# A state space layer on one core: the work at the change of sequence put at other places between TensorE's products

## The chip, the cores and the metric

One core of one Trainium2 chip. The metric is the device time of one execution in microseconds. The program is one launch of six layers; the change is in the first of them, the state space layer.

## What is computed

The input is 8 sequences (b) of 256 rows by 512. The layer projects each row to x, z, B, C (32 heads of 64) and one rate per head, runs a decaying state over the rows, gates, normalises over all 2048 columns, projects back and closes with a residual layer norm:

```python
zxbca = x @ W_in.T
x_t, z_t, b_t, c_t, a_log = split(zxbca)
decay = exp(-exp(a_log))
states = states * decay + x_t[..., None] * b_t[:, None, :]      # per row, per head
y = einsum(states, c_t) + x_t * D
y = y * silu(z_t)
y = (y - mean(y)) * rsqrt(var(y) + EPS) * gamma + beta
x = layernorm(x + y @ W_out.T)
```

## The kernel before, in words

The recurrence is done as products within a sequence: with run the running sum of the rates, the output is (C B^T, weighted by the exponential of differences of run) times x. Two heads make a pair; a sequence has 16 pairs (`PAIRS`), and the layer goes through 8 x 16 of them. Matrices are kept as two bfloat16 parts (`_hi`, `_lo`), so a product is three matmuls (`split_matmul`, lines 128 to 133: all of them show as L131).

The engines have a program each, written out by hand, and meet at semaphores only. `sequences` (line 401) sets the order of all of them; each engine passes its own `head`, `tail` and the rest. `head` is called with `behind`, which it calls in its middle, so that the tail of the pair before runs inside the head of the next.

- TensorE, `head` (519 to 562): B and C products into bc_ps; x, then z products into xz_ps; `start()`; the spread run into e_ps; `behind()`; then g_ps. `tail` (564 to 579): out_project of the pair before into acc_ps, then the y products.
- VectorE, `head` (615 to 643): bc_lo, xv_lo, the gate, `start()`, four exponent steps (decay), `behind()`, mix, dx. `tail`: y_raw and y.
- ScalarE: the `_hi` halves, tanh, the exponential (592), the square. GpSimd: ys_lo, the sums of y and of its square, mixs_lo (723 to 739).
- SyncE (446 to 458) stores res and loads x_sb and res.

What comes once in a sequence stands at the change. Ahead of the last tail of a sequence `turn` (462, VectorE 654) transposes the next x by TensorE into bc_ps and xz_ps, and ScalarE and VectorE split it into xt_hi and xt_lo. `rates` (474, 659) makes the rates and, in seven steps on VectorE, the running sum and its three bfloat16 parts. In pair 0 `begin` (495, 682) transposes run into y_ps and keeps it as run_col. In pair 1 `stats` (483, 672) sums y and its square over partitions into a corner of e_ps, and VectorE reads them. After pair 1 comes `close_inner` (688), after pair 2 `close_outer` (701): the moments of the layer norm, a power on GpSimd (745) and the two row operations that store res. `zero` (504) clears acc_ps at pair 1.

The first sequence and the last are written out apart from the loop over those between.

Of the kernel before, what the change touches and what calls it, by code (L numbers as in the profile page):

```python
# [16 lines left out]
NT = L // P  # L17
# [321 lines left out]
def ssm_layer(k, x_in, x_out):  # L339
# [11 lines left out]
    with ExitStack() as local:  # L351
# [46 lines left out]
        RUN_STEPS, LN_STEPS = 7, 4 + MOMENT_STEPS  # L398
        nothing = lambda *a: None

        def sequences(eng, head, tail, turn=nothing, rates=nothing, begin=nothing, ready=nothing, end=nothing, stats=nothing, close=(nothing, nothing)):

            def sequence(b, first, last):
                it = b * PAIRS

                def end_last():
                    ready(b)
                    if not first:  # L410
                        tail(it - 1, PAIRS - 1, 1)

                def begin_next():
                    if not last:
                        turn(b + 1)
                    tail(it + PAIRS - 2, PAIRS - 2, 0)
                head(it, 0, 0, end_last, lambda: begin(b))
                head(it + 1, 1, 1, lambda: tail(it, 0, 0), nothing if first else lambda: stats(b - 1))
                if not first:
                    close[0](b - 1)  # L420
                head(it + 2, 2, 0, lambda: tail(it + 1, 1, 1), nothing)
                if not first:
                    close[1](b - 1)
                head(it + 3, 3, 1, lambda: tail(it + 2, 2, 0), nothing)
                with eng.Fori(2, PAIRS // 2 - 1) as i:
                    for u in range(2):
                        j = 2 * i + u
                        head(it + j, j, u, lambda: tail(it + j - 1, j - 1, 1 - u), nothing)
                head(it + PAIRS - 2, PAIRS - 2, 0, lambda: tail(it + PAIRS - 3, PAIRS - 3, 1), nothing)
                head(it + PAIRS - 1, PAIRS - 1, 1, begin_next, nothing)  # L430
                if not last:
                    rates(b + 1)
            turn(0)
            rates(0)
            sequence(0, True, False)
            with eng.Fori(1, B - 1) as b:
                sequence(b, False, False)
            sequence(B - 1, False, True)
            tail(B * PAIRS - 1, PAIRS - 1, 1)
            end()  # L440
            stats(B - 1)
            close[0](B - 1)
            close[1](B - 1)

        @block.sync
        def _(sp):
# [14 lines left out]
        def _(pe):  # L461
# [11 lines left out]

            def rates(b):

                pe.wait_ge(xt_lo, 2 * (b + 1))
                pe.wait_ge(exponent_done, b * PAIRS)
                for t in range(KT):
                    last = split_matmul(pe, rate_ps, [w[:, t, A0:PROJ] for w in k.win], [x[:, t, :] for x in xt],
                                        t == 0, t == KT - 1, check=False)  # L480
                last.then_inc(rate_done, 1)
# [12 lines left out]

            def begin(b):

                pe.wait_ge(run_steps, RUN_STEPS * (b + 1))
                if not (isinstance(b, int) and b == 0):
                    pe.wait_ge(y_raw_done, b * PAIRS - 1)
                for i in range(NT):  # L500
                    last = pe.transpose(run_ps[:, i * P:(i + 1) * P], run[:, i * P:(i + 1) * P], k.ident[:])
                last.then_inc(run_turned, 1)

            def zero():

                for i in range(NT):
                    pe.matmul(acc_ps[:, i * DM:(i + 1) * DM], k.zeros_b[:], k.wout[0][:, 0, :], start=True, stop=False,
                              skip_group_check=True)

            def out_project(it, j):  # L510
                pe.wait_ge(y_hi, it + 1)
                pe.wait_ge(y_lo, it + 1)
                for i in range(NT):
                    last = split_matmul(pe, acc_ps[:, i * DM:(i + 1) * DM], [x[:, i * P:(i + 1) * P] for x in ys],
                                        [w[:, bass.ds(j, 1), :].rearrange("p o n -> p (o n)") for w in k.wout],
                                        False, True, check=False)
                last.then_inc(out_done, 1)

            def head(it, j, par, behind, start):

                pe.wait_ge(bc_lo, it)
                for n, col0 in enumerate((B0, C0)):
# [9 lines left out]
                for i in range(NT):  # L532
                    for t in range(KT):
                        split_matmul(pe, xz_ps[:, i * P:(i + 1) * P], [x[:, t, i * P:(i + 1) * P] for x in xt],
                                     [w[:, t, bass.ds(j * P, P)] for w in k.win], i + t == 0, t == KT - 1, check=False)
                for t in range(KT):
                    last = split_matmul(pe, xz_ps[:, L:2 * L], [w[:, t, bass.ds(Z0 + j * P, P)] for w in k.win],
                                        [x[:, t, :] for x in xt], False, t == KT - 1, check=False)
# [22 lines left out]
                                         start=False, stop=(u == 1), skip_group_check=True)  # L561
                last.then_inc(g_done, 1)

            def tail(it, j, par):
                if isinstance(j, int) and j == 1:
                    pe.wait_ge(acc_read, NT * ((it - 1) // PAIRS))
                    zero()
                if not (isinstance(it, int) and it == 0):
                    out_project(it - 1, (j - 1) % PAIRS if isinstance(j, int) else j - 1)

                pe.wait_ge(y_raw_done, it)
                pe.wait_ge(mix_hi, it + 1)
                pe.wait_ge(mix_lo, it + 1)
                for i, (lo, hi) in enumerate(((0, L), (L, EW))):
                    for n, (u, v) in enumerate(PARTS):
                        for h, r in enumerate(own):
                            last = pe.matmul(y_ps[r, i * P:L], xv[par][u][:, i, r], mixs[v][:, h, lo:hi], start=(i + n == 0),
                                             stop=(i == 1 and n == len(PARTS) - 1), skip_group_check=True)
                last.then_inc(y_done, 1)
# [2 lines left out]

        @block.scalar
        def _(act):
            def head(it, j, par, behind, start):
                act.wait_ge(bc_done, it + 1)
                act.copy(bc[0][:], flat(bc_ps[:])).then_inc(bc_hi, 1)  # L587
                act.wait_ge(xz_done, it + 1)
                act.copy(xv[par][0][:], flat(xz_ps[:, 0:L])).then_inc(xv_hi, 1)  # L589
                act.activation(th[:], xz_ps[:, L:2 * L], ACT.Tanh, scale=0.5).then_inc(th_done, 1)  # L590
                act.wait_ge(exponent_done, it + 1)
                act.activation(decay[:], decay[:], ACT.Exp, scale=-1.0).then_inc(decay_done, 1)  # L592
                behind()
                act.wait_ge(mix_done, it + 1)
                act.copy(mixs[0][:], mix[:]).then_inc(mix_hi, 1)  # L595

            def tail(it, j, par):
                act.wait_ge(y_gated, it + 1)
                act.copy(ys[0][:], y[:]).then_inc(y_hi, 1)  # L599
                act.wait_ge(sq_sum_done, it)  # L600
                act.activation(sq[:], y[:], ACT.Square).then_inc(sq_done, 1)
# [10 lines left out]

        @block.vector
        def _(dve):
            def head(it, j, par, behind, start):
                dve.wait_ge(bc_hi, it + 1)
                dve.tensor_tensor(bc[1][:], flat(bc_ps[:]), bc[0][:], ALU.subtract).then_inc(bc_lo, 1)  # L617
                dve.wait_ge(th_done, it + 1)
                dve.tensor_tensor(xv[par][1][:], flat(xz_ps[:, 0:L]), xv[par][0][:], ALU.subtract).then_inc(xv_lo, 1)  # L619

# [21 lines left out]
                    dve.wait_ge(y_raw_done, it - 1)  # L642
                dve.tensor_scalar(dx[par][:], g_v[:, :, EW:512], cols(k.d_col, j), None, ALU.mult).then_inc(dx_done, 1)

            def tail(it, j, par):
                dve.wait_ge(y_done, it + 1)
                dve.wait_ge(dx_done, it + 1)
                dve.tensor_tensor(y_raw[:], y_ps[:, 0:L], dx[par][:].rearrange("p i c -> p (i c)"), ALU.add).then_inc(y_raw_done, 1)
# [49 lines left out]
                    dve.scalar_tensor_tensor(res[:, i, :], acc[i], rstd[:, 0, i:i + 1], res[:, i, :], ALU.mult,  # L698
                                             ALU.add).then_inc(acc_read, 1)

            def close_outer(b):

                dve.wait_ge(acc_read, NT * (b + 1))
                step = Steps(dve, ln_steps, LN_STEPS * b + 4)
                layernorm_moments(dve, step, res, bn, mv)
                assert step.n + 4 == LN_STEPS
                dve.tensor_scalar(var[:, 1, :], mv[:, 1, :], LN_EPS, None, ALU.add).then_inc(var_ready, 1)
                dve.wait_ge(rstd_ready, 2 * b + 2)
                for i in range(NT):
                    dve.tensor_scalar(res[:, i, :], res[:, i, :], mv[:, 0, i:i + 1], rstd[:, 1, i:i + 1], ALU.subtract,  # L710
# [1 line left out]

            dve.memset(run[:], 0.0).then_inc(zeroed, 1)
            dve.wait_ge(zeroed, 1)
            sequences(dve, head, tail, turn, rates, begin, stats=stats, close=(close_inner, close_outer))

        @block.gpsimd
        def _(pool):
            def head(it, j, par, behind, start):
                start()  # L720
                behind()
                pool.wait_ge(mix_hi, it + 1)
                pool.tensor_tensor(mixs[1][:], mix[:], mixs[0][:], ALU.subtract).then_inc(mix_lo, 1)  # L723

            def tail(it, j, par):
                first, no = isinstance(j, int) and j == 0, k.zeros_b[:, 0:1].to_broadcast([P, L])
                pool.wait_ge(y_hi, it + 1)
                pool.tensor_tensor(ys[1][:], y[:], ys[0][:], ALU.subtract).then_inc(y_lo, 1)  # L728
# [17 lines left out]
                pool.wait_ge(var_ready, 2 * b + n + 1)  # L746
                pool.tensor_tensor(rstd[:, n, :], var[:, n, :], k.neg_half[:, 0:NT], ALU.pow).then_inc(rstd_ready, 1)

            sequences(pool, head, tail, stats=lambda b: (root(b, 0), bias(b)), close=(nothing, lambda b: root(b, 1)))

# [1748 lines left out]
```

## Time and profile before

| | |
|---|---|
| runs | 2742.22, 2742.61, 2743.2 us; median 2742.61 |
| profiled execution | 2745.25 us, its span 2743.5 us, mean granted clock 0.857 |
| busy of the span | PE 2039.8 us (74%), DVE 1812.7 (66%), ACT 1181.2 (43%), POOL 927.6 (34%) |
| the state space layer | about 120 to 1290 us of the span |

PE is TensorE's matmuls, PEld its weight loads, DVE VectorE, ACT ScalarE, POOL GpSimd. Times in rows are from the start of the span. Each row of the order of time has its start, its length, the engine, the line, the operation with what it writes and reads and, in brackets, how long the engine idled before it and what ended that. Matmuls overlap, so the cost of one is the distance to the start of the next and not its length.

### The profile page before, as it was taken

The numbers are of one execution on the slowest core, as the hardware profiler recorded it, in microseconds if no ns is written. First come the engines' busy times: TensorE is split into PE (matmuls) and PEld (weight loads), VectorE is DVE, ScalarE is ACT, GpSimd is POOL, SyncE is SP. The second block draws the span as 40 slices with busy tenths as digits, with TensorE's granted clock in tenths as the row PEclk, the third lists the DMA queues.
The fourth block names the chain that finished last, engine by engine and source line by source line (L and its number), as shares of the span: only waits on it lengthen the run. The fifth ranks groups of instructions, "written<-read, shape, count | busy, mean of one in ns | idle before, by whom it ended". The sixth has DMA issues, their size and how long they took to land. (4 is left out here: it accounts for less than half of the span.)

```text
span 2743.5 us, 53195 instructions
## 1 busy us (share of the span) xinstructions
PE 2039.8 (74%) x17914; PEld 1454.7 (53%) x17914; DVE 1812.7 (66%) x3678; ACT 1181.2 (43%) x2804; POOL 927.6 (34%) x816
## 2 busy tenths in 40 slices
PE   4699999999999999995763579989984222119970
PEld 4587777778787878784321245555542112104530
DVE  6556656575757575764786847777774999963434
ACT  3444443434343434342443237666662544413432
POOL 0044444444444444444221201111212465642226
PEclk8799999999999999998886689989986555559995
DMA  4400000000000000001421310001002143313335
GB/s 186 175 1 1 24 0 23 0 23 0 23 0 23 0 23 0 8 9 62 156 93 69 115 47 9 24 25 46 16 16 78 55 63 84 77 62 104 116 111 191
DMA packets 76369, 146.51 MB, mean 53 GB/s; under 512 B 7511, under 2 KB 17024, under 8 KB 75488
## 3 DMA queue, kind: packets, MB, share of 16 engines
q1 hardware_dynamic: 69520, 126.46, 14.1%
q0 software_dynamic: 6736, 18.66, 2.3%
q8 instruction: 58, 0.95, 0.1%
q14 instruction: 55, 0.45, 0.1%
HBM read 109.60 MB, written 35.49 MB: 53 GB/s over the span
## 5 line engine op out<-in xcount | busy, mean ns | idle before, releaser
L728 POOL TENSOR_TENSOR ys_lo<-y,ys_hi 128x256 bf16<-128x256 f32 x128 | 86.0, 672 | 610.0 <-ACT ys_hi L599 610.0
L131 PE MATMUL bc_ps<-xt_hi,win_hi 128*128 128x256 bf16 x1024 | 279.8, 273 | 0.0
L131 PE MATMUL bc_ps<-xt_lo,win_hi 128*128 128x256 bf16 x1024 | 279.7, 273 | 0.0
L131 PE MATMUL bc_ps<-xt_hi,win_lo 128*128 128x256 bf16 x1024 | 279.6, 273 | 0.0
L723 POOL TENSOR_TENSOR mixs_lo<-mix,mixs_hi 128x768 bf16<-128x768 f32 x128 | 211.0, 1648 | 135.7 <-ACT mixs_hi L595 135.7
L592 ACT ACTIVATE decay<-decay 128x768 f32<-128x768 f32 x128 | 108.2, 845 | 297.3 <-DVE decay L632 297.3
L619 DVE TENSOR_TENSOR xv_lo<-xz_ps,xv_hi 128x256 bf16<-128x256 f32 x128 | 54.2, 423 | 216.4 <-ACT th L590 216.4
L617 DVE TENSOR_TENSOR bc_lo<-bc_ps,bc_hi 128x512 bf16<-128x512 f32 x128 | 88.4, 691 | 138.2 <-ACT bc_hi L587 134.9
L131 PE MATMUL xz_ps<-win_lo,xt_hi 128*128 (+1 forms) x1024 | 178.2, 219 | 0.0
L131 PE MATMUL xz_ps<-win_hi,xt_hi 128*128 (+1 forms) x1024 | 178.2, 219 | 0.0
L131 PE MATMUL xz_ps<-win_hi,xt_lo 128*128 (+1 forms) x1024 | 178.1, 219 | 0.0
L632 DVE SCALAR_TENSOR_TENSOR decay<-e_ps,run_col,far 128x256 f32<-128x256 f32 (+1 forms) x512 | 177.6, 409 | 0.3
L1571 DVE TENSOR_REDUCE at_neg_top<-at_s_ps 128x2 f32<-128x512 f32 (+1 forms) x192 | 123.4, 684 | 62.7 <-PE at_s_ps L1417 59.8
L589 ACT CAST xv_hi<-xz_ps 128x256 bf16<-128x256 f32 x128 | 47.6, 372 | 260.5 <-PE xz_ps L131 260.5
L131 PE MATMUL xz_ps<-xt_hi,win_hi 128*128 128x256 bf16 x512 | 139.7, 273 | 0.0
L131 PE MATMUL xz_ps<-xt_lo,win_hi 128*128 128x256 bf16 x512 | 139.7, 273 | 0.0
L131 PE MATMUL xz_ps<-xt_hi,win_lo 128*128 128x256 bf16 x512 | 139.6, 273 | 0.0
L640 DVE TENSOR_TENSOR mix<-g_ps,decay 128x768 f32<-128x768 f32 x128 | 122.4, 957 | 20.1 <-ACT decay L592 18.8
L1681 POOL TENSOR_TENSOR at_rms<-at_ms,neg_half 128x16 f32<-128x16 f32 x16 | 48.9, 3058 | 235.3 <-DVE at_ms L1607 235.3
L595 ACT CAST mixs_hi<-mix 128x768 bf16<-128x768 f32 x128 | 106.5, 832 | 48.8 <-DVE mix L640 46.8
L1413 PE MATMUL at_s_ps<-at_keys,at_q 32*128 32x512 f32 (+1 forms) x512 | 118.8, 563 | 2.1 <-ACT at_prob_first L1507 1.2
L1507 ACT ACTIVATE at_prob_last<-at_s_ps,at_neg_top 128x256 f32<-128x256 f32 x256 | 118.3, 484 | 0.8
(480 smaller groups left out, 6669.5 us busy)
## 6 DMA issues: line engine op xcount, KB each, us to landing
in_rows<-in_L_attn_W_in_dram SPq DMA_DIRECT2D x16, 1024.0 KB, 5.3
expert_rows<-mo_y SPq DMA_DIRECT2D x39, 256.0 KB, 2.0
out_rows<-in_L_attn_W_out_dram SPq DMA_DIRECT2D x4, 1024.0 KB, 11.4
x_sb<-in_x_dram SPq DMA_DIRECT2D x8, 512.0 KB, 4.5
res<-in_x_dram SPq DMA_DIRECT2D x8, 512.0 KB, 3.8
x_scratch<-res SPq DMA_DIRECT2D x8, 512.0 KB, 2.8
cx_x<-x_scratch SPq DMA_DIRECT2D x8, 512.0 KB, 5.5
cx_c<-in_ctx_dram SPq DMA_DIRECT2D x8, 512.0 KB, 6.3
```

Source lines behind the costliest of these rows:

```text
L131: last = pe.matmul(out, lhs[i], rhs[j], start=start and n == 0, stop=stop and n == len(PARTS) - 1, skip_group_check=not check)
L592: act.activation(decay[:], decay[:], ACT.Exp, scale=-1.0).then_inc(decay_done, 1)
L595: act.copy(mixs[0][:], mix[:]).then_inc(mix_hi, 1)
L617: dve.tensor_tensor(bc[1][:], flat(bc_ps[:]), bc[0][:], ALU.subtract).then_inc(bc_lo, 1)
L619: dve.tensor_tensor(xv[par][1][:], flat(xz_ps[:, 0:L]), xv[par][0][:], ALU.subtract).then_inc(xv_lo, 1)
L632: last = dve.scalar_tensor_tensor(decay[:, h, lo:hi], e_ps[:, h * L + i * P:(h + 1) * L], r_s, k.far[:, 0:hi - lo], ALU.subtract, ALU.max)
L640: dve.tensor_tensor(mix[:], g_v[:, :, 0:EW], decay[:], ALU.mult).then_inc(mix_done, 1)
L723: pool.tensor_tensor(mixs[1][:], mix[:], mixs[0][:], ALU.subtract).then_inc(mix_lo, 1)
L728: pool.tensor_tensor(ys[1][:], y[:], ys[0][:], ALU.subtract).then_inc(y_lo, 1)
L1413: pe.matmul(ps[:, g * width:(g + 1) * width], q[par][rs, m, i * P:(i + 1) * P], keys[par][rs, m, :, 0:(i + 1) * P], start=(g == 0), stop=F ...
L1507: last = act.activation(prob[i][p % 4][:, h, r, :], ps[:, c0:c0 + w], ACT.Exp, bias=neg_top[p % 4][:, col], accum_out=total[r][par][:, p, ...
L1571: dve.tensor_reduce(neg_top[p % 4][:, 4 * i + 2 * h:4 * i + 2 * h + len(parts)], ps[:].rearrange("p (g c) -> p g c", c=w), AX.X, ALU.max, ...
```

## The change

Each move is made in `sequences` or in one engine's part. On TensorE out_project goes ahead of the turn (last tail but one of a sequence) and ahead of the wait for run_col (last tail): `tail` takes `before_y`, called between out_project and the y products. VectorE's and ScalarE's tails call it first, which keeps their order. The rates wait for each half of xt_lo apart. `begin` transposes run after the second of the seven steps and waits for the rest behind the transposes. The statistics go from the end of pair 1's x and z products to between them (`halfway`); on VectorE from behind the gate to behind bc_lo. `zero` is dropped, and pair 0's out_project starts the sum. `close_outer` is cut in two: `moments` stays after pair 2, the row operations go after pair 3.

```diff
-        def sequences(eng, head, tail, ..., close=(nothing, nothing)):
+        def sequences(eng, head, tail, ..., close=(nothing, nothing, nothing)):
...
                 def end_last():
-                    ready(b)
-                    if not first:
-                        tail(it - 1, PAIRS - 1, 1)
+                    if first:
+                        ready(b)
+                    else:
+                        tail(it - 1, PAIRS - 1, 1, lambda: ready(b))
 
                 def begin_next():
-                    if not last:
-                        turn(b + 1)
-                    tail(it + PAIRS - 2, PAIRS - 2, 0)
+                    tail(it + PAIRS - 2, PAIRS - 2, 0, nothing if last else lambda: turn(b + 1))
                 head(it, 0, 0, end_last, lambda: begin(b))
-                head(it + 1, 1, 1, lambda: tail(it, 0, 0), nothing if first else lambda: stats(b - 1))
+                head(it + 1, 1, 1, lambda: tail(it, 0, 0), nothing, nothing if first else lambda: stats(b - 1))
...
                 head(it + 3, 3, 1, lambda: tail(it + 2, 2, 0), nothing)
+                if not first:
+                    close[2](b - 1)
...
             def rates(b):
-                pe.wait_ge(xt_lo, 2 * (b + 1))
                 pe.wait_ge(exponent_done, b * PAIRS)
                 for t in range(KT):
+                    if t % 2 == 0:
+                        pe.wait_ge(xt_lo, 2 * b + t // 2 + 1)
...
             def begin(b):
-                pe.wait_ge(run_steps, RUN_STEPS * (b + 1))
+                pe.wait_ge(run_steps, RUN_STEPS * b + 2)
...
                 last.then_inc(run_turned, 1)
-
-            def zero():
...
+                pe.wait_ge(run_steps, RUN_STEPS * (b + 1))
 
             def out_project(it, j):
+                first = isinstance(j, int) and j == 0
...
-                                        False, True, check=False)
+                                        first, True, check=False)
...
                                      [w[:, t, bass.ds(j * P, P)] for w in k.win], i + t == 0, t == KT - 1, check=False)
+                halfway()
                 for t in range(KT):
...
-            def tail(it, j, par):
+            def tail(it, j, par, before_y=nothing):
                 if isinstance(j, int) and j == 1:
                     pe.wait_ge(acc_read, NT * ((it - 1) // PAIRS))
-                    zero()
                 if not (isinstance(it, int) and it == 0):
                     out_project(it - 1, (j - 1) % PAIRS if isinstance(j, int) else j - 1)
+                before_y()
...
                 dve.tensor_tensor(bc[1][:], flat(bc_ps[:]), bc[0][:], ALU.subtract).then_inc(bc_lo, 1)
+                halfway()
                 dve.wait_ge(th_done, it + 1)
...
-            def close_outer(b):
+            def moments(b):
...
                 dve.tensor_scalar(var[:, 1, :], mv[:, 1, :], LN_EPS, None, ALU.add).then_inc(var_ready, 1)
+
+            def close_outer(b):
                 dve.wait_ge(rstd_ready, 2 * b + 2)
```

The calls of `sequences` pass VectorE's `close` as (close_inner, moments, close_outer) and GpSimd's as (nothing, its second power, nothing). GpSimd's `head` calls `halfway` and then `start`, both at its front.

## Rows read from the trace of the kernel before

**Rows 1.** Stretches: from 136 to 1265 us, busy us of each engine, granted clock.

```profile
136.00:1265.00 1129.00, 1091.81 (x12414) 881.21 (x12412) 715.98 (x1608) 464.06 (x908) 485.35 (x526) 1.00 0.03 10
```

**Rows 2.** Order of time, PE: first B product of pairs 15, 0, 1, 2, 4, 5.

```profile
540.89 0.27 PE L131 MATMUL bc_ps<-xt_hi,win_hi 128*128 128x256 bf16 x1
...
553.25 0.28 PE L131 MATMUL bc_ps<-xt_hi,win_hi 128*128 128x256 bf16 x1
...
564.06 0.27 PE L131 MATMUL bc_ps<-xt_hi,win_hi 128*128 128x256 bf16 x1
...
574.17 0.27 PE L131 MATMUL bc_ps<-xt_hi,win_hi 128*128 128x256 bf16 x1
...
592.59 0.27 PE L131 MATMUL bc_ps<-xt_hi,win_hi 128*128 128x256 bf16 x1
...
600.92 0.27 PE L131 MATMUL bc_ps<-xt_hi,win_hi 128*128 128x256 bf16 x1
```

**Rows 3.** Waits, 125 to 1275 us: who for whom, total us, times, longest.

```profile
PE bc_ps L470 <- DVE gate L623: 9.8, 7, 1.4
...
PE g_ps L556 <- DVE xv_lo L619: 9.3, 8, 1.3
PE acc_ps L131 <- DVE run_col L685: 8.6, 7, 1.3
...
PE e_ps L544 <- DVE st L676: 5.7, 7, 0.8
...
PE y_ps L501 <- DVE run L669: 3.7, 7, 0.5
...
PE e_ps L131 <- DVE xt_lo L657: 1.4, 1, 1.4
```

**Rows 4.** Order of time, PE, pairs 15 and 0: turn, out_project, y, rates, out_project.

```profile
547.95 0.63 PE L470 MATMUL bc_ps<-ident,x_sb 128*128 128x128 f32 x4 [1.41 <-DVE gate L623]
...
548.86 0.38 PE L131 MATMUL acc_ps<-wout_hi,ys_hi 128*128 128x512 bf16 x1
...
550.24 0.30 PE L577 MATMUL y_ps<-mixs_hi,xv_hi 128*64 128x256 bf16 x2
...
551.84 0.28 PE L131 MATMUL e_ps<-xt_hi,win_hi 128*32 128x256 bf16 x1
...
561.21 0.39 PE L131 MATMUL acc_ps<-wout_hi,ys_hi 128*128 128x512 bf16 x1 [1.32 <-DVE run_col L685]
```

**Rows 5.** Order of time, DVE, the same boundary.

```profile
547.39 0.41 DVE L623 SCALAR_TENSOR_TENSOR gate<-th,xz_ps 128x256 f32<-128x256 f32 x1
...
550.49 0.69 DVE L657 TENSOR_TENSOR xt_lo<-bc_ps,xt_hi 128x512 bf16<-128x512 f32 x1 [1.38 <-ACT xt_hi L606]
551.10 0.68 DVE L657 TENSOR_TENSOR xt_lo<-xz_ps,xt_hi 128x512 bf16<-128x512 f32 x1
...
558.68 0.42 DVE L669 TENSOR_TENSOR run<-rate,run_mid 32x256 bf16<-32x256 f32 x1
```

**Rows 6.** Order of time, POOL, DVE and PE: last sum, statistics, e of pair 1.

```profile
566.05 0.72 POOL L739 TENSOR_TENSOR y_sq<-y_sq,sq 128x256 f32<-128x256 f32 x1
...
570.89 0.15 DVE L676 TENSOR_SCALAR st<-e_ps 128x4 f32<-128x4 f32 x1
...
571.10 0.28 PE L544 MATMUL e_ps<-run,sel 96*128 96x256 bf16 x1 [0.82 <-DVE st L676]
```

**Rows 7.** DVE after pair 2 in time; then line 53: shortest, median, longest ns.

```profile
588.58 0.17 DVE L707 TENSOR_SCALAR var<-mv 128x2 f32<-128x2 f32 x1
...
589.57 1.00 DVE L710 TENSOR_SCALAR res<-res,mv,rstd 128x512 f32<-128x512 f32 x2 [0.82 <-POOL rstd L747]
...
L53 DVE TENSOR_TENSOR mv<-bn x8: 163/1292/1292, 297.8 to 1284.1; 128x2 f32<-128x2 f32 x8
```

**Rows 8.** Line 664, the scan: shortest, median and longest ns of eight.

```profile
L664 DVE TENSOR_TENSOR_SCAN run<-ones,rate x8: 679/2013/2016, 128.6 to 1128.8; 32x256 f32<-32x256 f32 x8
```

**Rows 9.** Stretches: 416 to 420 us, in the boundary before; columns as in rows 1.

```profile
416.00:420.00 4.00, 3.71 (x22) 1.57 (x24) 1.65 (x7) 0.84 (x1) 0.00 (x0) 0.57 0.00 0
```

More of the change, by code:

```diff
@@ L399, in ssm_layer, with sequences @@
         nothing = lambda *a: None
-        def sequences(eng, head, tail, turn=nothing, rates=nothing, begin=nothing, ready=nothing, end=nothing, stats=nothing, close=(nothing, nothing)):
+        def sequences(eng, head, tail, turn=nothing, rates=nothing, begin=nothing, ready=nothing, end=nothing, stats=nothing, close=(nothing, nothing, nothing)):
             def sequence(b, first, last):
@@ L441, in sequences @@
             stats(B - 1)
-            close[0](B - 1)
-            close[1](B - 1)
+            for part in close:
+                part(B - 1)
         @block.sync
@@ L502, in begin @@
                 last.then_inc(run_turned, 1)
-            def zero():
-                for i in range(NT):
-                    pe.matmul(acc_ps[:, i * DM:(i + 1) * DM], k.zeros_b[:], k.wout[0][:, 0, :], start=True, stop=False,
-                              skip_group_check=True)
+                pe.wait_ge(run_steps, RUN_STEPS * (b + 1))
             def out_project(it, j):
+                first = isinstance(j, int) and j == 0
                 pe.wait_ge(y_hi, it + 1)
@@ L515, in out_project, with head @@
                                         [w[:, bass.ds(j, 1), :].rearrange("p o n -> p (o n)") for w in k.wout],
-                                        False, True, check=False)
+                                        first, True, check=False)
                 last.then_inc(out_done, 1)
-            def head(it, j, par, behind, start):
+            def head(it, j, par, behind, start, halfway=nothing):
                 pe.wait_ge(bc_lo, it)
@@ L584, in _, with head @@
         def _(act):
-            def head(it, j, par, behind, start):
+            def head(it, j, par, behind, start, halfway=nothing):
                 act.wait_ge(bc_done, it + 1)
@@ L595, in head, with tail @@
                 act.copy(mixs[0][:], mix[:]).then_inc(mix_hi, 1)
-            def tail(it, j, par):
+            def tail(it, j, par, before_y=nothing):
+                before_y()
                 act.wait_ge(y_gated, it + 1)
@@ L614, in _, with head @@
         def _(dve):
-            def head(it, j, par, behind, start):
+            def head(it, j, par, behind, start, halfway=nothing):
                 dve.wait_ge(bc_hi, it + 1)
                 dve.tensor_tensor(bc[1][:], flat(bc_ps[:]), bc[0][:], ALU.subtract).then_inc(bc_lo, 1)
+                halfway()
                 dve.wait_ge(th_done, it + 1)
@@ L643, in head, with tail @@
                 dve.tensor_scalar(dx[par][:], g_v[:, :, EW:512], cols(k.d_col, j), None, ALU.mult).then_inc(dx_done, 1)
-            def tail(it, j, par):
+            def tail(it, j, par, before_y=nothing):
+                before_y()
                 dve.wait_ge(y_done, it + 1)
@@ L714, in _, with head @@
             dve.wait_ge(zeroed, 1)
-            sequences(dve, head, tail, turn, rates, begin, stats=stats, close=(close_inner, close_outer))
+            sequences(dve, head, tail, turn, rates, begin, stats=stats, close=(close_inner, moments, close_outer))
         @block.gpsimd
         def _(pool):
-            def head(it, j, par, behind, start):
+            def head(it, j, par, behind, start, halfway=nothing):
+                halfway()
                 start()
@@ L723, in head, with tail @@
                 pool.tensor_tensor(mixs[1][:], mix[:], mixs[0][:], ALU.subtract).then_inc(mix_lo, 1)
-            def tail(it, j, par):
+            def tail(it, j, par, before_y=nothing):
                 first, no = isinstance(j, int) and j == 0, k.zeros_b[:, 0:1].to_broadcast([P, L])
@@ L747, in root @@
                 pool.tensor_tensor(rstd[:, n, :], var[:, n, :], k.neg_half[:, 0:NT], ALU.pow).then_inc(rstd_ready, 1)
-            sequences(pool, head, tail, stats=lambda b: (root(b, 0), bias(b)), close=(nothing, lambda b: root(b, 1)))
+            sequences(pool, head, tail, stats=lambda b: (root(b, 0), bias(b)), close=(nothing, lambda b: root(b, 1), nothing))
 HEADS, HD = 16, 16
```

## The prediction, made before the changed kernel had run

> **What bounds the kernel now.** First the busy times of each engine over the state space layer [rows 1]: of 1129 us, TensorE is busy for 1091.81 and VectorE for 715.98, with ScalarE and GpSimd under 490. So TensorE sets this layer's time, and only what fills its gaps, or shortens its own work, can help. Next, where the gaps lie: the start of each pair's first product on TensorE [rows 2]. Inside a sequence the starts are 8.33 us apart (592.59 to 600.92). Around the change of sequence they are 12.36 (pair 15), 10.81 (pair 0), 10.11 (pair 1), and 18.42 for pairs 2 and 3 together. Against 8.33 each, a boundary costs 4.03 + 2.48 + 1.78 + 1.76 = 10.05 us, and there are seven: 70 us, 2.6% of the kernel. The waits view [rows 3] then names the gaps that end on another engine's work, in totals over seven or eight waits: 9.8 us for the gate ahead of the turning of x (1.4 each), 3.7 for the running sums, 8.6 for run_col, 5.7 for the statistics being read, 9.3 for xv_lo in pair 3. The rest of the 10 us is TensorE's own work there (turns, rates, statistics, zeroing).
>
> The yardstick: rows 1 to 9 come from a profiled execution of 2745.25 us (span 2743.5 and 1.75 around it), which stands 2.64 above the median of 2742.61. I work in differences and take them off the median.
>
> **From pair 15 to pair 0: out_project goes ahead of the turn and of run_col.** In the rows the turn waits until 547.95 for the gate; the six products of out_project run after it, from 548.86 to 550.24, so they cost 1.38 [rows 4]. Moved ahead of the turn, they fill that wait of 1.41, and the turn starts at 547.95 as before, since the gate ends at 547.39 + 0.41 = 547.80 [rows 5]. The y products then start at 548.86. But what follows is not TensorE's: ScalarE's exponential of pair 15 stands ahead of its copies of x, for which VectorE waits 1.38, and xt_lo's two halves end at 551.18 and 551.78 [rows 5]. None of this moves, because ScalarE and VectorE keep their order (their tails call the turn first, as before). With each half waited for where it is needed, rates start at about 551.24 instead of 551.84 [rows 4], so 0.60 is gained for the moment. It is lost again: VectorE goes through y, mix, the rate and the scan in its old order, and the last running sum still ends at 558.68 + 0.42 = 559.10 [rows 5], then bc_lo, xv_lo, the gate and run_col, which still releases TensorE at 561.21 [rows 4]. The transposes moved ahead of the last five steps take their 0.27 off a stretch that ends at the same point, so I cost that part at nothing: its cover is VectorE's chain, and without it it would be worth those 0.27. What is gained in all is what stands after 561.21: before, out_project, y and g ran there up to 564.06; now out_project (1.38, and 0.02 of switching) has been done while run_col was made. **1.40 per boundary.** Bounds: nothing, if VectorE's chain gets later by as much; 1.41 + 0.54 + 1.32 = 3.27, if all three waits vanished. I take 1.40, as the chain keeps its order. New waits are left: about 0.7 ahead of rates, 0.9 ahead of e, 0.5 ahead of y.
>
> **Pair 1: statistics between the x and the z products.** Now they take 1.78 [rows 2], of which 0.82 is the wait for VectorE to read them [rows 6]: it is late since it first does xv_lo and the gate. In the new place VectorE comes from bc_lo and has nothing to do until the z products are done, so the read follows at once: 0.06 to notice, 0.15 to read, 0.06 back (571.04 to 571.10) [rows 6]. 0.96 + 0.27 leaves 1.23, so **0.55 per boundary**. Behind the waiting instruction stand the z products, and ScalarE's xv_hi waits for those; behind VectorE's wait stands xv_lo, which needs them too. The sums on GpSimd end at 566.05 + 0.72 = 566.77 now [rows 6], and the statistics start at 571.10 - 1.78 = 569.32, 5.26 after the pair; in the new place they start the twelve z products earlier (1.4, as the twelve of rates from 551.84 to 553.25) in a pair that starts 1.40 earlier, at about 566.5. The y products from which the sums come are also done 1.40 earlier, of which VectorE passes on what its decay leaves, so the sums should be there by some tenths; where not, pair 1 gives those back. The power and the bias on GpSimd follow 1.5 earlier and leave its tail in place. Bounds: nothing gained, if VectorE is still late; at most 0.82.
>
> **Pair 2: zeroing dropped.** The two 512-column products cost 2 x 0.22, by 1.38 for six [rows 4]: **0.44**, and the first product now starts the sum at the same price. The wait for acc_read moves up against it by 0.4 and is just met (about 0.2 left); nothing else hangs on it.
>
> **Pair 3: normalisation after the moments moved one pair on.** VectorE finishes the moments at 588.75, waits 0.82 for GpSimd's power and runs two row operations, until 590.57 [rows 7]; only then bc_lo and xv_lo, for which TensorE waits 1.32 [rows 2, 3]. bc_lo can now start 1.82 earlier. The due time also comes 0.44 earlier without the zeroing, so 1.32 + 0.44 = 1.76 must be made up: it is, by 0.06. **1.32 per boundary**, bounds 0 and 1.32. The 1.00 of row operations lands behind pair 3's dx, in VectorE's free time: (1129 - 716) over some 127 pairs is 3.2 a pair [rows 1]. The store of a sequence leaves SyncE about 3 us later and the loads queued behind it also; they are not wanted before the next change, some 100 us on (12 x 8.33).
>
> **Sum.** 7 x (1.40 + 0.55 + 0.44 + 1.32) = 26.0; the zeroing of the first sequence, 0.44; at the layer's start the wait for xt_lo (1.4 in rows 3) is split; that is worth 0.7 at most, one half of xt_lo, and I take 0.4, as TensorE is still at its low clock there. That is 26.8. In one boundary the granted clock averaged 0.57 over 4 us, which is 1.2 GHz for most of it [rows 9]: 3.71 busy, at full clock some 2.1, so 1.6 lost. It came behind the waits of 0.54 and 1.32 of that boundary; with less idle there I expect it gone. 28.4 in all: 2745.25 becomes 2716.9, and the median 2742.61 becomes **2714.2**.
>
> **The rivals.**
> *VectorE stays late behind the moments.* The row operations now run beside GpSimd's long stretch of ys_lo, sums and mixs_lo, not beside its idle time. A two-input operation of two elements took 1.29 beside that work and 0.16 without [rows 7]. If each of the two row operations and the moments is held like that by 1.13, pair 3 and pair 4 give back the 1.32: 2714.2 + 7 x 1.32 = 2723.4. Against it: 3.2 of slack in each pair. The Trainium skill (SBUF — State Buffer, Who interferes with whom) has a rule that speaks for this: VectorE in a two-port mode, a tensor_scalar among them, and GpSimd share a port pair that one of them holds for a whole instruction; the two durations agree with it. 14%.
> *The chain between the sequences shortens too.* The scan takes 2.01 in seven cases and 0.68 in one [rows 8]. Were it free of its hold, the 1.33 would come off the stretch that I take as fixed: 7 x 1.33 = 9.3, 2704.9. Nothing on VectorE or GpSimd moves ahead of it, so 7%.
> *The waits only change places.* If the new waits ahead of e and y grow by what out_project frees, and the read of the statistics is as late as now, 7 x 1.95 = 13.7 goes: 2727.9. The fixed order on VectorE speaks against it. 8%.
> *The clock (the one on the slower side).* TensorE would then idle in more, shorter places: 0.7, 0.9, 0.5 at each change. A stretch at 1.2 GHz costs 1.6 [rows 9]. It happened once in seven boundaries before. If one came at every boundary, 7 x 1.6 = 11.2 goes: 2725.4, 5%. Slower than before by over 0.2% only from some 22 of them, over three at each boundary: 2714.2 + 22 x 1.6 = 2749.4. Against it: 2.5 us of idle (0.2 + 0.7 + 0.9 + 0.5 + 0.3) in place of 5.4 (1.41 + 0.54 + 1.32 + 0.82 + 1.32). 2%.
>
> **How the numbers follow.** Forecast 64%, by itself 2711 to 2718 (the 0.06 of margin in pair 3, the low clock once or twice, the start). With the rivals up to 2723.4 and part of the fast one, 2708 to 2723 holds about 8 in 10. About 0.2%, 5.5 us, is what a measurement of this kernel can tell from no change. All cases but the far clock end are over that, so faster 0.95; within it 0.03, for mixtures of the last two; slower 0.02.
>
> **What would show it.** Starts of pairs around a change: 12.36 becomes 11.8, 10.81 becomes 10.0, 10.11 becomes 9.6, pairs 2 and 3 take 8.33 each (sum 6.3 over 8.33 in place of 10.05). The turn follows out_project without a wait over 0.3; y follows run_col; VectorE still goes from the gate of pair 15 to run_col in 13.8 us; e waits for the last running sum, not for the transposes. It is wrong if that stretch of 13.8 has changed, if pair 3 still waits for xv_lo, or if the read of the statistics still costs 0.8.

## The result, and the profile after

| | before | after |
|---|---|---|
| median (runs) | 2742.9 us (2742.22 to 2743.85, 4) | 2716.58 us (2714.87 to 2720.56, 4) |
| ratio, 95% interval | | 0.9906 [0.9889, 0.9923]: 26 us less |
| profiled execution, span | 2745.25, 2743.5 us | 2720.56, 2718.8 us |
| first B product to last out_project of the layer | 1148.5 us | 1121.3 us |

The last line, called the layer below, is the one to compare: it came out at 1121.3 in both profiles of the changed kernel, while what lies behind it took between 1464.3 and 1472.4 us over the twelve profiles of this study, with code there that is the same in all. One part of the layer spreads too. Its first pair begins while TensorE is still at 1.2 GHz (granted clock 0.50 just ahead of it) and takes 7.97 to 9.47 over the twelve profiles, at mean granted clocks from 0.99 down to 0.83 (8.74 at 0.90 before, 9.12 at 0.87 after). only_zero, which starts as the kernel before does, has 9.44. So a difference between two layers can hold up to 1.5 us that no edit explains; where it matters, the sum of the pairs at the seven boundaries is given beside it.

The starts of the first B product of pairs 15, 0, 1, 2, 3 and 4, in order of time on TensorE (they answer to [rows 2]):

```profile
533.50 0.27 PE L131 MATMUL bc_ps<-xt_hi,win_hi 128*128 128x256 bf16 x1
...
545.25 0.28 PE L131 MATMUL bc_ps<-xt_hi,win_hi 128*128 128x256 bf16 x1
...
555.27 0.27 PE L131 MATMUL bc_ps<-xt_hi,win_hi 128*128 128x256 bf16 x1
...
564.88 0.27 PE L131 MATMUL bc_ps<-xt_hi,win_hi 128*128 128x256 bf16 x1
...
573.21 0.27 PE L131 MATMUL bc_ps<-xt_hi,win_hi 128*128 128x256 bf16 x1
...
581.54 0.27 PE L131 MATMUL bc_ps<-xt_hi,win_hi 128*128 128x256 bf16 x1
```

Pair 15 takes 11.75 where it took 12.36, pair 0 10.02 for 10.81, pair 1 9.61 for 10.11, pairs 2 and 3 8.33 each for 18.42 together. Which waits are left on TensorE, by the waits view of 120 to 1260 us (who for whom, total us, times, longest):

```profile
PE e_ps L543 <- DVE run L671: 5.8, 7, 0.8
...
PE e_ps L131 <- DVE xt_lo L659: 5.5, 8, 0.8
...
PE y_ps L576 <- DVE run_col L687: 1.8, 5, 0.4
PE xz_ps L131 <- DVE st L678: 1.8, 7, 0.3
...
PE g_ps L555 <- DVE xv_lo L620: 0.6, 1, 0.6
```

The gate's 9.8 of [rows 3] is down to 0.11 each; xv_lo's 9.3 is 0.6, once, in the first sequence; the statistics cost 0.26 in place of 0.82 each; run_col 0.36 at five boundaries in place of 1.32, and nothing at the first and the last. In their place stand the wait of e for the last running sum (0.85 each) and that of rates for xt_lo (0.68). TensorE's rates, e and y over one boundary, in order of time (they answer to [rows 4]):

```profile
543.84 0.28 PE L131 MATMUL e_ps<-xt_hi,win_hi 128*32 128x256 bf16 x1 [0.68 <-DVE xt_lo L659]
...
551.77 0.39 PE L543 MATMUL e_ps<-run,sel 96*128 96x256 bf16 x2 [0.85 <-DVE run L671]
...
553.82 0.30 PE L576 MATMUL y_ps<-mixs_hi,xv_hi 128*64 128x256 bf16 x2 [0.36 <-DVE run_col L687]
```

VectorE's rows over the same boundary, in order of time, answer to [rows 5]:

```profile
540.00 0.41 DVE L624 SCALAR_TENSOR_TENSOR gate<-th,xz_ps 128x256 f32<-128x256 f32 x1
...
543.09 0.69 DVE L659 TENSOR_TENSOR xt_lo<-bc_ps,xt_hi 128x512 bf16<-128x512 f32 x1 [1.38 <-ACT xt_hi L606]
...
551.29 0.42 DVE L671 TENSOR_TENSOR run<-rate,run_mid 32x256 bf16<-32x256 f32 x1
...
553.55 0.22 DVE L687 COPY run_col<-y_ps 128x64 f32<-128x64 f32 x1
```

The gate starts at 540.00 and TensorE's y is released at 553.82: 13.82, as from 547.39 to 561.21 before. After pair 2 VectorE and then GpSimd show (they answer to [rows 7]):

```profile
579.28 0.17 DVE L709 TENSOR_SCALAR var<-mv 128x2 f32<-128x2 f32 x1
579.38 0.69 DVE L617 TENSOR_TENSOR bc_lo<-bc_ps,bc_hi 128x512 bf16<-128x512 f32 x1
...
584.27 1.59 DVE L714 TENSOR_SCALAR res<-res,mv,rstd 128x512 f32<-128x512 f32 x2
585.78 0.68 DVE L617 TENSOR_TENSOR bc_lo<-bc_ps,bc_hi 128x512 bf16<-128x512 f32 x1
587.70 0.42 DVE L620 TENSOR_TENSOR xv_lo<-xz_ps,xv_hi 128x256 bf16<-128x256 f32 x1 [1.24 <-ACT th L589]
```

```profile
583.98 0.73 POOL L739 TENSOR_TENSOR y_sum<-y_sum,y 128x256 f32<-128x256 f32 x1
584.66 0.91 POOL L744 TENSOR_TENSOR y_sq<-y_sq,sq 128x256 f32<-128x256 f32 x1
585.54 1.82 POOL L728 TENSOR_TENSOR mixs_lo<-mix,mixs_hi 128x768 bf16<-128x768 f32 x1
```

The row of 1.59 holds both row operations; apart they are:

```profile
584.27 0.72 DVE L714 TENSOR_SCALAR res<-res,mv,rstd 128x512 f32<-128x512 f32 x1
...
584.91 0.95 DVE L714 TENSOR_SCALAR res<-res,mv,rstd 128x512 f32<-128x512 f32 x1
```

bc_lo follows the moments at once. The two row operations, now beside GpSimd's work, take 1.59 instead of 1.00; but VectorE idles 1.24 ahead of the next xv_lo, so nothing waits for them.

### The profile page after: what moved, and what is told of

Read it like the earlier page. It is cut to its first block and busy times, and to the rows that moved or that the text cites. A ratio compares the mean times of both kernels' runs of the same rounds, so it can differ in the third digit from the quotient of the medians.

```text
span 2718.8 us, 53177 instructions
## 1 busy us (share of the span) xinstructions
PE 2038.4 (75%) x17898; PEld 1455.6 (54%) x17898; DVE 1811.0 (67%) x3678; ACT 1181.1 (43%) x2804; POOL 929.9 (34%) x816
```

## The experiments

Pairs are the distances between starts at a boundary inside the loop, of which there are five. At the first boundary and the last, pair 0 is shorter (10.45 and 10.44 before, 9.58 and 9.64 after): ahead of its bc_lo VectorE idles 0.2 there, and 0.57 where the loop goes back to its start. The layer is the stretch defined above; ratios are to the kernel before.

| kernel | pair 15 | 0 | 1 | 2 | 3 | layer | ratio [95%] |
|---|---|---|---|---|---|---|---|
| before | 12.36 | 10.81 | 10.11 | 8.77 | 9.65 | 1148.5 | |
| after | 11.76 | 10.01 | 9.60 | 8.33 | 8.33 | 1121.3 | 0.9906 [0.9889, 0.9923] |
| only_ahead | 12.36 | 9.41 | 10.11 | 8.77 | 9.65 | 1137.4 | 0.9968 [0.9958, 0.9978] |
| only_waits | 12.31 | 10.85 | 10.11 | 8.77 | 9.65 | 1148.8 | 1.0003 [0.9992, 1.0014] |
| only_zero | 12.36 | 10.81 | 10.12 | 8.33 | 10.09 | 1148.4 | 0.9995 [0.9982, 1.0008] |
| rows_back | 11.76 | 10.00 | 9.60 | 8.33 | 10.09 | 1133.8 | 0.9943 [0.9927, 0.9959] |
| stats_back | 11.76 | 10.01 | 10.11 | 8.33 | 8.33 | 1125.1 | 0.9919 [0.9895, 0.9942] |
| double_scan | 11.76 | 10.72 | 9.60 | 8.33 | 8.33 | 1126.6 | 0.9930 [0.9904, 0.9956] |
| free_scan | 11.76 | 8.67 | 9.60 | 8.33 | 8.33 | 1110.9 | 0.9884 [0.9865, 0.9903] |
| copies_only | 11.02 | 9.49 | 9.61 | 8.33 | 8.33 | 1110.9 | 0.9866 [0.9834, 0.9897] |
| copies_first | 11.02 | 8.57 | 9.61 | 8.33 | 8.33 | 1105.6 | 0.9846 [0.9824, 0.9868] |
| after_again | 11.76 | 10.01 | 9.61 | 8.33 | 8.33 | 1121.3 | 0.9911 [0.9885, 0.9937] |

**only_ahead**: the kernel before with the order of out_project alone.

```diff
-                    ready(b)
...
+                        tail(it - 1, PAIRS - 1, 1, lambda: ready(b))
...
+                    tail(it + PAIRS - 2, PAIRS - 2, 0, nothing if last else lambda: turn(b + 1))
```

> The kernel before with out_project alone put ahead of the turn and of run_col; rates and begin wait as before. Theory (VectorE's chain from the gate of pair 15 to run_col of pair 0 is fixed, and only what stands behind run_col gets shorter): 1.40 us at each of seven boundaries, 9.8 us less than before in all, so about 2733; starts of pairs around the change 12.36 -> about 11.8 or 12.0 and 10.81 -> about 10.0, pair 1 and pairs 2, 3 as before. Rival (the waits only change places): under 2 us less. Rival (all three waits go): 7 x 3.27 = 22.9 us less.

Measured: 12.36 and 9.41, so 1.40 a boundary, as the theory has it; at the first boundary and the last, where the wait for run_col was 0.97 and 1.03 before, it is 1.13 and 1.19. The split was off: pair 15 stays at 12.36, since rates still wait for both halves of xt_lo; all of it shows in pair 0.

**only_waits**: the kernel before with the divided waits alone.

```diff
-                pe.wait_ge(xt_lo, 2 * (b + 1))
+                    if t % 2 == 0:
+                        pe.wait_ge(xt_lo, 2 * b + t // 2 + 1)
...
+                pe.wait_ge(run_steps, RUN_STEPS * b + 2)
```

> The kernel before with only the two waits divided: rates wait for each half of xt_lo, and the transposes of run start after the second of seven steps. Theory (that stretch ends with VectorE's chain anyway): within 1 us of before; only the start of the layer can give some tenths. Rival (each divided wait pays its own length, 0.14 and 0.27 at each boundary): 2.9 us less than before.

Measured: pair 15 is 0.05 shorter and pair 0 0.04 longer; the ratio is 1.0003. TensorE's wait for run_col has grown from 1.32 to 1.88 instead. Dividing a wait whose end lies on another engine's chain moves it, and no more.

**only_zero**: the kernel before without `zero()`, out_project of pair 0 with `start=first`.

> The kernel before with the zeroing alone dropped (pair 0's out_project starts the sum). Theory (pair 3 waits for VectorE's normalisation, so a pair 2 that is 0.44 shorter only makes that wait 0.44 longer): starts of pairs 2 and 3 go from 8.77 and 9.65 to 8.33 and 10.09, nothing at seven boundaries, 0.44 in the first sequence alone; the time within 1 us of before. Rival (the dropped products count wherever they stood): 8 x 0.44 = 3.5 us less than before.

Measured: 0.44 off pair 2 and 0.44 onto pair 3. In the change the zeroing is worth its 0.44 only since the normalisation left pair 3.

**rows_back**: the changed kernel with the row operations behind the moments again.

```diff
                     close[1](b - 1)
+                    close[2](b - 1)
...
-                if not first:
-                    close[2](b - 1)
```

> The changed kernel with the two row operations of the layer norm put back behind the moments after pair 2. Theory (bc_lo must make up 1.32 and the 0.44 of the dropped zeroing): pairs 2 and 3 go from 8.33 each to 8.33 and about 10.1, 7 x 1.76 = 12.3 us more than the changed kernel, about 2728.9. Rival (the old stall of 1.32 alone returns): 9.2 more, 2725.8. Rival (the wait for GpSimd's power and the row operations cost nothing there): the same as the changed kernel.

Measured: pair 3 at 10.09, the layer 12.5 longer. The waits view of its layer, with what TensorE's g waits for:

```profile
PE g_ps L554 <- DVE xv_lo L619: 12.4, 8, 1.7
```

1.7 at each of the seven boundaries (the eighth wait, 0.6, is in the first sequence), where [rows 3] had 1.3: the 0.44 of the zeroing is in it.

**stats_back**: the changed kernel with `stats` as the start of pair 1 again, in place of halfway.

> The changed kernel with the statistics back behind the z products, where VectorE reads them after xv_lo and the gate. Theory (the read is late there by VectorE's two operations): pair 1 goes from 9.60 back to 10.11, TensorE waits 0.82 in place of 0.26 for the read, 7 x 0.51 = 3.6 us more than the changed kernel. Rival (a wait between two products of one pair costs as much as one behind them): the same as the changed kernel. Rival (VectorE's four small operations ahead of the exponent delay pair 1 further now): more than 10.11.

Measured: 10.11, and the layer 3.8 longer; e waits 5.7 for the statistics, seven times 0.8, as in [rows 3].

**double_scan**: the scan twice, the first uncounted.

```diff
+                dve.tensor_tensor_scan(run[0:H, :], ...).then_inc(rescanned, 1)
+                dve.wait_ge(rescanned, b + 1)
                 step(dve.tensor_tensor_scan(run[0:H, :], ...))
```

> The changed kernel with the scan done twice in each sequence (the first result is overwritten by the same one). Theory (VectorE's chain from the gate of pair 15 to run_col sets the boundary): the second scan runs free of GpSimd's mixs_lo and takes 0.68, with 0.03 of step, so pair 0 grows by 0.71 at seven boundaries, 5.0 us in the layer. Rival (TensorE's own work sets it): nothing, or less than 2 us. Rival (a longer wait also brings the low clock): 1.6 more at a boundary where the granted clock falls.

Measured: pair 0 at 10.72, 0.71 more; the layer 5.3 longer. The first and the second scan by line (shortest, median, longest ns):

```profile
L666 DVE TENSOR_TENSOR_SCAN run<-ones,rate x8: 679/2015/2017, 127.2 to 1107.9; 32x256 f32<-32x256 f32 x8
```

```profile
L668 DVE TENSOR_TENSOR_SCAN run<-ones,rate x8: 678/678/679, 127.9 to 1109.9; 32x256 f32<-32x256 f32 x8
```

The same instruction on the same data takes 2.015 at the first place, seven times of eight, and 0.678 right behind it.

**free_scan**: the changed kernel, GpSimd's mixs_lo of pair 15 behind the running sum.

```diff
                 pool.wait_ge(mix_hi, it + 1)
+                if isinstance(j, int) and j == PAIRS - 1 and not (...):
+                    pool.wait_ge(run_steps, RUN_STEPS * ((it - j) // PAIRS + 2))
```

> The changed kernel with GpSimd's mixs_lo of pair 15 kept back until the seven steps of the running sum are done, so that the scan runs beside an idle GpSimd. Theory (the scan's 2.01 instead of 0.68 is the hold by mixs_lo, and VectorE's chain sets the boundary): the scan takes 0.68 in all eight cases, TensorE's y of pair 15 starts 1.33 earlier, 7 x 1.33 = 9.3 us less than the changed kernel, about 2707. Rival (the scan is slow there for another reason): it stays at 2.01 and the time does not move, or grows as mixs_lo comes late. Rival (another chain ends at the same point): the scan gets short and the time does not follow.

Before this edit, in the changed kernel, GpSimd's mixs_lo and the scan stand like this, in order of time:

```profile
547.69 1.70 POOL L728 TENSOR_TENSOR mixs_lo<-mix,mixs_hi 128x768 bf16<-128x768 f32 x1
```

```profile
547.91 2.02 DVE L666 TENSOR_TENSOR_SCAN run<-ones,rate 32x256 f32<-32x256 f32 x1
```

The scan begins 0.22 into mixs_lo and ends 0.54 behind its end (549.93 and 549.39).

Measured: the scan by line, and GpSimd's operation in order of time:

```profile
L666 DVE TENSOR_TENSOR_SCAN run<-ones,rate x8: 679/679/680, 128.8 to 1096.6; 32x256 f32<-32x256 f32 x8
```

```profile
545.68 1.64 POOL L730 TENSOR_TENSOR mixs_lo<-mix,mixs_hi 128x768 bf16<-128x768 f32 x1 [2.72 <-DVE run L671]
```

0.679 in all eight, and pair 0 is 1.34 shorter: the scan was held by mixs_lo, and the chain through it did set the boundary. At the first boundary and the last pair 0 gains 1.02 and 1.08 only: TensorE had no wait for run_col left there, and its own work ends the stretch sooner. The seven boundaries together are 8.8 shorter, for 9.3 forecast; most of what the layer gains beyond that (10.4) is the first pair, 8.02 in place of 9.12.

**copies_only** and **copies_first**: ScalarE's copies of the turned x ahead of its exponential of pair 15, on the changed kernel and on free_scan.

```diff
+                if isinstance(j, int) and j == PAIRS - 1 and not (...):
+                    turn((it - j) // PAIRS + 1)
                 act.wait_ge(exponent_done, it + 1)
                 act.activation(decay[:], decay[:], ACT.Exp, scale=-1.0).then_inc(decay_done, 1)
...
             def tail(it, j, par, before_y=nothing):
-                before_y()
```

> The version with the free scan, and ScalarE's two copies of the turned x ahead of its exponential of pair 15 in place of behind it. Theory (the exponential is what xt_hi waits for): xt_lo starts 1.2 earlier, rates follow the products of pair 15 without the wait of 0.68, VectorE's chain ends 1.2 earlier, and TensorE's own out_project then sets the point where y starts, 0.8 earlier: pair 15 11.76 -> about 11.05, pairs 15 and 0 together 0.8 less, 7 x 0.8 = 5.6 us less than the version with the free scan, about 2706. Rival (the exponential, now behind, is late for mix of pair 15): mix and the chain behind it lose the 1.2 again and nothing is gained.

> The changed kernel with ScalarE's two copies of the turned x ahead of its exponential of pair 15, and the scan still held by GpSimd. Theory (one chain, from the gate of pair 15 by the turn, the copies, xt_lo, y, mix, the rate and the scan to run_col, sets pairs 15 and 0 together, so what is taken out of it anywhere comes off in full until TensorE's own work is reached): 1.24 less at each boundary, 11.76 + 10.01 -> about 20.5, 7 x 1.24 = 8.7 us less than the changed kernel, more than the 5.3 that the same move gave where the scan was free. Rival (the two moves gain apart from each other): 5.3 less. Rival (the scan, earlier, meets GpSimd's mixs_lo for longer): less than 4.

Measured: pairs 15 and 0 together 21.77, 20.51 with the copies alone (1.26 less), 20.43 with the free scan alone (1.34 less), 19.59 with both (2.18 less, not 2.60). The forecasts were 1.24 for the copies alone and 0.8 on top of the free scan, where 0.84 came. The two do not add up, as one chain carries both until TensorE's own work ends the stretch: in copies_first no wait of TensorE for xt_lo, run or run_col is left at a boundary. In copies_only the seven boundaries together are 8.9 shorter, for 8.7 forecast; the layer's 10.4 again holds a shorter first pair (7.97). copies_first has the lowest median of the study, 2702.0 us.

**after_again**: the changed kernel unchanged.

> The changed kernel once more, on the chip of the next run. Theory (the pairs are fixed and the rest of the program spreads by some us from run to run): starts of pairs as in its first profile (11.76, 10.01, 9.60, 8.33, 8.33), the stretch from the first product to the last out_project 1121.3 within 1 us, and a median between 2713 and 2720. Rival (its 2716.58 holds a cost of the change that the rows of the layer don't show): the parts ahead of the layer or behind it are longer than those of the kernel before by over 3 us in this profile too.

Measured: median 2718.39 (2716.63 to 2720.17), the layer 1121.3 again, the stretch behind it 1468.6 (1468.2 in the first profile, 1467.2 before), the stretch ahead of it 126.1 (129.3 and 127.8). No cost of the change shows outside the layer.

## Why the prediction held, and where it was off

**The mechanism** was the forecast one. out_project ahead of the turn and of run_col: 1.40 forecast, 1.40 measured (23.17 to 21.77, and alone in only_ahead), with the stretch of 13.82 unchanged. Pair 1: 0.55 forecast, 0.51 measured, and stats_back gives it back. Pair 2: 0.44 and 0.44. Pair 3: 1.32 and 1.32, the margin of 0.06 sufficed. A boundary is 3.67 shorter; 3.71 was forecast.

**The size** of the total was off by 2.4 us: 2714.2 against 2716.58. By the rows the layer gives 27.2, in which its first pair is 0.38 longer; ahead of it the wait for xt_lo went from 1.40 to 0.71. Together 27.9 of the forecast 28.4 are found. The start alone gave 0.3 net where 0.4 was forecast, and part of that is chance, as the first pair depends on when the clock rises. The medians are only 26.3 apart; what these rows show beyond that would have to be lost elsewhere in the program, where two executions differ by more than 1.6, and the two medians of the changed kernel are 1.8 apart. It is not settled further.

**The low clock.** 1.6 was taken for one stretch; 1.54 is measured (pair 0 at 12.35 among 10.81). That it goes was a judgement, and the profiles agree with it: the three programs whose TensorE waits longest for run_col (1.32 before, 1.88 in only_waits, 1.55 in only_zero) each have one such pair 0, of 12.35, 12.43 and 12.29; in the others pair 0 has the length of the table at every boundary in the loop. only_ahead, which keeps waits of 1.27 for xt_lo and 0.54 for run, is among those without. But each program was profiled once and the changed one twice, the runs that were not profiled don't show it, and no experiment changes that one wait alone: which wait brings the low clock is not shown. The stretch of only_zero, with the granted clock as the number after the five busy times:

```profile
842.00:847.00 5.00, 5.00 (x42) 3.13 (x41) 2.65 (x7) 1.57 (x3) 0.96 (x2) 0.66 0.00 0
```

**The step that missed** is the free time behind pair 3: 1.00 of row operations was put there, and they take 1.59, as GpSimd's y_sq and mixs_lo run beside them and grow too, from 0.73 and 1.64 to 0.91 and 1.82. So the mechanism of the first rival is there. Its price is nothing, for two reasons. The hold is shorter than the 1.13 an operation that the rival took from [rows 7]: the row operations end 0.28 and 0.29 behind the GpSimd operation that was running as they started (y_sum to 584.71, y_sq to 585.57), so they grow by 0.17 and 0.41 only (from 0.55 and 0.54). And VectorE's idle time, 1.24 of which is still left ahead of the next xv_lo, takes that up. The Trainium skill (SBUF — State Buffer, Who interferes with whom) has it that VectorE in a two-port mode, or with two inputs in SBUF while the GpSimd operation reads SBUF, shares a port pair with GpSimd, that the one that comes first has it for a whole instruction, and that the other is blocked. The row operations, which end right behind the GpSimd operation before them, agree with it, and so do free_scan and double_scan, with 0.68 against 2.01 for one instruction with two inputs.

**The fast rival** (the scan without its hold) did not come with the change: 2.015 as before. Its price was right: 1.33 forecast a boundary, 1.34 once free_scan took the hold away. The clock rival and the one in which waits only change places did not occur. The new waits were put at 0.7, 0.9 and 0.5, and are 0.68, 0.85 and 0.36. With those ahead of the turn (0.11) and of the z products (0.26) TensorE idles 2.3 at a change; the prediction's five terms for this add up to 2.6, not to the 2.5 that it gives.

## What to carry to other kernels

Where a wait ends on another engine's chain, first find where that chain begins and ends: work put into the wait counts in full as far as the wait is long enough (only_ahead), a divided or earlier wait counts nothing (only_waits), and so does less work in front of the next wait (only_zero). What is taken out of the chain itself counts until the engine's own work ends the stretch (free_scan, copies_first). A short operation that takes three times its shortest time is worth a look at what GpSimd does beside it.

## What was not expected

Moving one GpSimd operation behind VectorE's seven steps and two ScalarE copies ahead of an exponential was worth another 14.6 us at the seven boundaries, with no engine doing less; the layer's 15.7 (1121.3 to 1105.6) holds a first pair that is 1.1 shorter besides. And the low clock came at one of the boundaries that look alike in the loop, the second of all seven in two programs and the fifth in only_zero.
